# Mixing attention probabilities with the values two row tiles at a time in a four-layer graph network

### What is the reference?

```python
h = jnp.maximum(_layernorm(x), 0.0)
x = x + L1(h, adj)
# L1, D = 32, H = 8:
q, k, v = heads(h @ Wq.T + bq), heads(h @ Wk.T + bk), heads(h @ Wv.T + bv)
scores = jnp.einsum('bhnd,bhmd->bhnm', q, k) / math.sqrt(D)
scores = jnp.where(adj[:, None] == 0, -jnp.inf, scores)
w = softmax(scores, axis=-1)
out = jnp.einsum('bhnm,bhmd->bhnd', w, v)          # the mix
out = out.transpose(0, 2, 1, 3).reshape(b, n, e) @ Wo.T + bo
# L2: edge_score(a) = leaky_relu(einsum('bid,bjd->bij', h * a, h)), a chosen by
# adj == 1, 2, 3, 4 (elsewhere -9e15), softmax, then alpha @ h
```

### What does the change do?

- The mix takes a pair of row tiles. Each of its matmuls moves 2 x 128 columns, from two places of `attend_probs`, into 256 columns of the bank. Where the places are in descending order, the two tiles stand swapped in the bank, and `column_of` gives the column to the steps behind (the spread of the denominators, the output product).
- `attend_probs` has three places in place of two. Room for it comes from `ha` (scaled features of layer 2), which has one buffer and not two, and from `over`, which goes: the count of edge types writes into `mask[1]`.
- The orders of all engines and the bank table are new, and the passes begin at another point of the loop. The step `mix` occurs 4 times a graph, before 8 times.

```diff
 PE_ORDER = [
-    (2, "census"), (2, "edge", 2), (2, "edge", 0), (2, "edge", 3), (2, "edge", 1), (2, "edge_rest"), (1, "turn", 1, 0),
...
-    (1, "scores", 0, 2, 3), (1, "mix", 0, 0), (1, "mix", 0, 1), (1, "probs_turn", 0, 0, 2), (1, "probs_turn", 0, 2, 2),
...
+    (2, "edge_gather", 1), (2, "edge_gather", 0), (1, "scores", 0, 0, 1), (1, "scores", 0, 3, 0), (1, "scores", 0, 1, 1),
...
+    (1, "probs_turn", 0, 2, 2), (0, "project", 0, 0), (1, "scores", 1, 1, 1), (1, "scores", 0, 2, 3), (1, "mix", 0, 0),
...
+    (0, "project", 0, 1), (1, "spread", 0), (1, "mix", 0, 1), (1, "probs_turn", 1, 0, 0), (0, "peak", 0),
...
+    (1, "scores", 1, 3, 3), (1, "mix", 1, 0), (1, "probs_turn", 1, 2, 2), (1, "probs_turn", 1, 3, 2),
+    (1, "probs_turn", 1, 1, 3), (1, "probs_turn", 1, 0, 3), (1, "probs_turn", 1, 3, 3), (1, "probs_turn", 1, 2, 3),
+    (1, "spread", 1), (1, "mix", 1, 1), (1, "census"), (1, "output", 1), (1, "output", 0), (0, "gather", 0, 0),
...
 S_SLOTS = 6
-P_SLOTS = 2
+P_SLOTS = 3
...
-        ha = sb("ha", [P, 2, DC, N], F32)
-        over = sb("over", [P, NT * N], BF16)
+        ha = sb("ha", [P, DC, N], F32)
...
-            return divmod(last, NT), int(tile < P_SLOTS)
+            return (last // NT, last % NT // 2), int(tile < P_SLOTS)
+
+        def column_of(gr, t):
+
+            first = gr * NT + t // 2 * 2
+            return t if first % P_SLOTS < (first + 1) % P_SLOTS else t ^ 1
...
                     if name == "count_over_one":
+
+                        rest_passed.wait(act, graph - 1)
+                        edge_taken.wait(act, graph - 1)
                         adjc_copied.wait(act, graph)
-                        nc.scalar.activation(over[:, :], adjc[1][:, :, :].rearrange("p t n -> p (t n)"), ACT.Relu,
+                        nc.scalar.activation(mask[1][:, :, :].rearrange("p t n -> p (t n)"),
+                                             adjc[1][:, :, :].rearrange("p t n -> p (t n)"), ACT.Relu,
                                              bias=minus_one[:, :], accum_out=over_one[:, :]).then_inc(counted.sem, 1)
...
                     if name == "edge_mask":
                         edge_taken.wait(dve, graph - 1)
                         adjc_copied.wait(dve, graph)
+                        counted.wait(dve, graph)
                         type_mask(0).then_inc(edge_masked.sem, 1)
...
                     if name == "mix":
-                        gr, t = args
-                        if gr == 0 and t == 0:
+                        gr, pair = args
+                        if gr == 0 and pair == 0:
                             values_ready.wait(pe, graph)
                         for copies in (probs_copied[gr], probs_moved[gr]):
-                            copies.wait(pe, graph, *(step for step in copies.nth if step[-1] == t))
-                        if t == 0:
+                            copies.wait(pe, graph, *(step for step in copies.nth if step[-1] // 2 == pair))
+                        if pair == 0:
                             await_empty(pe, now, step)
                         bank = banks[bank_of["mix", gr, 0]]
+                        low, high = sorted((gr * NT + 2 * pair + a) % P_SLOTS for a in range(2))
                         for q in range(NT):
                             for hh in range(HPG):
                                 e = (gr * HPG + hh) * HD
-                                last = nc.tensor.matmul(bank[hh * HD:(hh + 1) * HD, t * P:(t + 1) * P], values[:, q, e:e + HD],
-                                                        attend_probs[:, (gr * NT + t) % P_SLOTS, hh, q * P:(q + 1) * P],
+                                mixed_rows = bank[hh * HD:(hh + 1) * HD, pair * 2 * P:(pair + 1) * 2 * P]
+                                last = nc.tensor.matmul(mixed_rows.rearrange("d (a n) -> d a n", a=2), values[:, q, e:e + HD],
+                                                        attend_probs[:, low:high + 1:high - low, hh, q * P:(q + 1) * P],
                                                         start=(q == 0), stop=(q == NT - 1))
                         last.then_inc(mixed[gr].sem, 1)
...
-                        turn(now, step, lambda t: rden_wide[:, t]).then_inc(rden_spread[gr].sem, 1)
+                        turn(now, step, lambda t: rden_wide[:, column_of(gr, t)]).then_inc(rden_spread[gr].sem, 1)
...
-                        project_nodes(now, step, heads, j, woT, divided).then_inc(output_filled.sem, 1)
+                        project_nodes(now, step, heads, j, woT, divided, column_of).then_inc(output_filled.sem, 1)
```

More of the change, by code:

```diff
@@ L44 @@
[L44 to L48, removed]
@@ L54 @@
[L54 to L58, removed]
@@ L59 @@
[L59 to L63, removed]
@@ L64 @@
-    (0, "gather", 0, 0), (0, "gather", 0, 1), (0, "gather", 0, 3), (1, "turn", 2, 1), (1, "turn", 2, 0),
-    (0, "gather", 0, 2),
+    (2, "edge_gather", 1), (2, "edge_gather", 0), (1, "scores", 0, 0, 1), (1, "scores", 0, 3, 0), (1, "scores", 0, 1, 1),
+    (2, "edge_gather", 2), (1, "scores", 0, 2, 0), (1, "scores", 0, 1, 0), (2, "edge_gather", 3),
+    (1, "probs_turn", 0, 0, 1), (1, "probs_turn", 0, 1, 1), (1, "probs_turn", 0, 2, 0), (1, "scores", 0, 0, 0),
+    (1, "probs_turn", 0, 1, 0), (1, "scores", 0, 1, 2), (1, "probs_turn", 0, 3, 0), (1, "scores", 0, 3, 1),
@@ new lines @@
+    (1, "scores", 0, 2, 2), (0, "turn", 0, 0), (1, "scores", 0, 0, 2), (1, "scores", 0, 1, 3), (1, "v", 0),
+    (2, "turn", 3, 0), (2, "turn", 3, 1), (1, "scores", 0, 2, 1), (1, "probs_turn", 0, 3, 1), (1, "probs_turn", 0, 0, 0),
+    (2, "project", 3, 3), (2, "project", 3, 2), (2, "project", 3, 1), (2, "project", 3, 0), (1, "probs_turn", 0, 1, 2),
+    (1, "scores", 0, 3, 3), (2, "target", 3), (2, "peak", 3), (1, "probs_turn", 0, 2, 1), (1, "probs_turn", 0, 0, 2),
+    (0, "turn", 0, 1), (1, "scores", 0, 3, 2), (1, "scores", 0, 0, 3), (1, "probs_turn", 0, 3, 3), (1, "scores", 1, 0, 0),
@@ new lines @@
+    (1, "probs_turn", 0, 2, 2), (0, "project", 0, 0), (1, "scores", 1, 1, 1), (1, "scores", 0, 2, 3), (1, "mix", 0, 0),
+    (0, "project", 0, 2), (1, "probs_turn", 0, 1, 3), (1, "probs_turn", 0, 0, 3), (0, "project", 0, 3),
+    (1, "probs_turn", 0, 3, 2), (1, "scores", 1, 2, 0), (1, "probs_turn", 0, 2, 3), (1, "scores", 1, 1, 0),
+    (0, "project", 0, 1), (1, "spread", 0), (1, "mix", 0, 1), (1, "probs_turn", 1, 0, 0), (0, "peak", 0),
+    (0, "target", 0), (1, "scores", 1, 0, 1), (1, "scores", 1, 3, 0), (2, "gather", 3, 2), (2, "gather", 3, 0),
@@ new lines @@
+    (1, "scores", 1, 2, 1), (1, "probs_turn", 1, 2, 0), (1, "probs_turn", 1, 1, 1), (1, "scores", 1, 0, 2),
+    (1, "probs_turn", 1, 1, 0), (1, "probs_turn", 1, 3, 0), (1, "scores", 1, 3, 2), (1, "scores", 1, 1, 2),
+    (2, "gather", 3, 3), (1, "probs_turn", 1, 2, 1), (1, "scores", 1, 3, 1), (1, "scores", 1, 2, 2),
+    (1, "scores", 1, 0, 3), (1, "probs_turn", 1, 0, 1), (1, "scores", 1, 2, 3), (2, "gather", 3, 1),
+    (1, "probs_turn", 1, 3, 1), (1, "probs_turn", 1, 0, 2), (1, "probs_turn", 1, 1, 2), (1, "scores", 1, 1, 3),
@@ new lines @@
+    (1, "scores", 1, 3, 3), (1, "mix", 1, 0), (1, "probs_turn", 1, 2, 2), (1, "probs_turn", 1, 3, 2),
+    (1, "probs_turn", 1, 1, 3), (1, "probs_turn", 1, 0, 3), (1, "probs_turn", 1, 3, 3), (1, "probs_turn", 1, 2, 3),
+    (1, "spread", 1), (1, "mix", 1, 1), (1, "census"), (1, "output", 1), (1, "output", 0), (0, "gather", 0, 0),
+    (0, "gather", 0, 1), (0, "gather", 0, 2), (1, "turn", 2, 0), (1, "turn", 2, 1), (0, "gather", 0, 3), (1, "edge", 2),
+    (1, "edge", 3), (1, "edge", 0), (1, "edge", 1), (1, "edge_rest"), (0, "turn", 1, 0), (0, "turn", 1, 1), (0, "qk", 0),
@@ L66 @@
+    (0, "qk", 1), (0, "qk", 3), (0, "qk", 2), (1, "edge_turn", 2), (1, "edge_turn", 1), (1, "edge_turn", 0),
+    (1, "edge_turn", 3), (0, "v", 1),
 ]
 DVE_ORDER = [
-    (3, "score_max", 3), (2, "rowmax", 0, 3, 1), (3, "z", 3), (2, "rowmax", 0, 0, 3), (2, "rowmax", 0, 3, 3),
-    (2, "probs_move", 0, 3, 1), (2, "rowmax", 1, 1, 0), (2, "rowmax", 0, 1, 3), (2, "probs_move", 0, 3, 2),
-    (3, "weigh", 3, 0), (3, "weigh", 3, 3), (3, "adj_apply", 3, 0), (2, "rowmax", 0, 2, 3), (3, "weigh", 3, 2),
@@ L72 @@
[L72 to L76, removed]
@@ L92 @@
-    (2, "edge_add", 0), (2, "stats", 3, 0), (2, "moments", 3), (1, "rowmax", 0, 2, 0), (1, "rowmax", 0, 2, 1),
-    (1, "probs_move", 0, 3, 0), (1, "values", 0), (1, "rowmax", 0, 1, 0), (1, "rowmax", 0, 3, 2), (1, "rowmax", 0, 0, 2),
-    (1, "rowmax", 0, 2, 2), (1, "rowmax", 0, 1, 2),
+    (2, "elu_merge", 1), (2, "elu_add", 1), (2, "stats", 1, 2), (2, "stats", 1, 3), (2, "moments", 1),
+    (3, "edge_take", 2), (3, "edge_take", 3), (3, "edge_take", 0), (3, "edge_take", 1), (3, "edge_rest"),
+    (3, "edge_max", 2), (3, "edge_max", 3), (3, "edge_max", 1), (3, "edge_max", 0), (3, "edge_slope", 2), (3, "edge_neg"),
@@ new lines @@
+    (1, "stats", 0, 2), (3, "edge_slope", 1), (3, "edge_slope", 3), (2, "lo", 0), (3, "edge_slope", 0), (2, "lo", 1),
```

(105 more changed lines are left out.)

50 lines of the change are left out of this document (removed), and 16 rows, old and new, of the table BANK_TABLE.

### What did one profiled run look like?

The page is one execution under the profiler, slowest core; times in us unless marked ns, Lnnn a source line. Parts: engine busy times, 40 slices in busy tenths (PEclk is TensorE's granted clock), DMA queues, the critical chain, the costliest instruction groups (busy, mean ns, idle before and its releaser), DMA issues. The chain is left out here.

```text
span 2999.9 us, 65689 instructions
## 1 busy us (share of the span) xinstructions
PE 2829.9 (94%) x21620; PEld 2160.5 (72%) x21620; DVE 2343.8 (78%) x6234; ACT 2271.9 (76%) x5250; POOL 349.1 (12%) x362
## 2 busy tenths in 40 slices
PE   5899999999999999999999999999999999999985
PEld 3677777777777777777777777777777787777764
DVE  3687788888778888778888778888778888778873
ACT  2788777888777888777888777888777888777872
POOL 1011110111110111110111110111110111110100
PEclk8999999999999999999999999999999999999997
DMA  2223221222221222221222221222221222221210
GB/s 74 71 72 85 72 85 40 68 77 84 70 84 38 66 77 84 70 84 38 66 77 84 70 84 38 66 77 84 70 84 39 66 77 84 70 84 41 58 64 8
DMA packets 223949, 204.74 MB, mean 68 GB/s; under 512 B 82304, under 2 KB 199296, under 8 KB 223872
## 3 DMA queue, kind: packets, MB, share of 16 engines
q1 hardware_dynamic: 221664, 201.66, 22.7%
q10 hardware_dynamic: 2208, 2.10, 0.2%
HBM read 103.03 MB, written 50.33 MB: 51 GB/s over the span
## 5 line engine op out<-in xcount | busy, mean ns | idle before, releaser
L831 ACT ACTIVATE row_scores<-row_scores,rowmin 128x512 f32<-128x512 f32 x1024 | 736.6, 729 | 34.0 <-DVE rowmin L1041 33.6
L1041 DVE CUSTOM_DVE_ANT_0 row_scores<-bank,mask 128x512 f32<-128x512 f32 x1024 | 674.6, 686 | 58.5 <-PE bank L1191 19.3
L1185 PE MATMUL bank<-ident,row_scores 128*128 128x128 f32 x4096 | 552.2, 275 | 4.8 <-DVE z_hi L968 2.8
L1185 PEld LDWEIGHTS bank<-ident,row_scores 128*128 128x128 f32 x4096 | 470.3, 141 | 89.2 <-issue 30.6
L840 ACT COPY attend_probs<-bank 128x512 f32<-128x512 f32 x768 | 420.0, 588 | 8.3 <-PE bank L1185 4.5
L718 POOL TENSOR_TENSOR rstd<-veps,minus_half 128x4 f32<-128x4 f32 x128 | 130.2, 1017 | 2518.3 <-DVE veps L952 2518.3
L1191 PE MATMUL bank<-ks,qs 96*128 96x512 f16 x1024 | 340.7, 382 | 7.1 <-DMA ks<-head_parts 4.0
L779 ACT ACTIVATE hs<-xs,norm_bias,rstd 128x256 f32<-128x256 f32 x384 | 199.0, 591 | 178.3 <-POOL norm_bias L721 178.3
L1279 PE MATMUL bank<-attend_probs,values 128*32 128x128 f32 x8192 | 268.2, 276 | 0.0
L1191 PE MATMUL bank<-wh,back_probs 128*128 128x257 f32 x1024 | 251.1, 389 | 9.9 <-DVE back_probs L984 9.9
L1191 PE MATMUL bank<-w_scored,hT 128*128 128x258 f32 x1024 | 251.5, 389 | 2.8 <-ACT hT L790 1.3
(11 more groups left out here) (105 smaller groups left out, 4544.6 us busy)
## 6 DMA issues: line engine op xcount, KB each, us to landing
adj_in<-in_adj SPq DMA_DIRECT2D x32, 1024.0 KB, 6.8
qs<-head_parts SPq DMA_DIRECT2D x192, 128.0 KB, 3.0
ks<-head_parts SPq DMA_DIRECT2D x192, 128.0 KB, 2.8
x_new<-in_x SPq DMA_DIRECT2D x32, 512.0 KB, 3.8
head_parts<-hi SPq DMA_DIRECT2D x64, 256.0 KB, 2.1
head_parts<-lo SPq DMA_DIRECT2D x64, 256.0 KB, 2.4
adjc<-adjc SPq DMA_DIRECT2D x32, 512.0 KB, 7.4
adjT<-adjT SPq DMA_DIRECT2D x32, 512.0 KB, 2.8
```

Of the source, the lines that this page charges most:

```text
L831: nc.scalar.activation(row_scores[:, slot], row_scores[:, slot], ACT.Exp, scale=-1.0, bias=rowmin[:, gr, n:n + 1], accum_out=row_den[:, gr ...
L1041: nc.vector.tensor_tensor_reduce(out=row_scores[:, slot_of(gr, hh, t)], in0=banks[bank_of["scores", gr, hh, t]][:, :], in1=mask[0][:, t], ...
L1185: last = nc.tensor.transpose(bank[:, t * P:(t + 1) * P], src(t), ident[:, :])
```

### How long did it take before?

| | before |
|---|---|
| time, median of 3 runs | 3000.3 us (2997.23 to 3004.21) |
| the profiled execution: its own time / its span | 3001.66 us / 2999.9 us |
| mean granted clock of TensorE | 0.987 |
| TensorE matmul busy | 2829.9 us (94%), 21,620 instructions |
| VectorE busy | 2343.8 us (78%) |
| ScalarE busy | 2271.9 us (76%) |
| GpSimd busy | 349.1 us (12%) |

### What was expected?

TensorE, busy 87.3 of 90.0 us a pass, was taken as the bound; mixes would save 26 to 35 us, new orders shift 16 us either way. It took 23 us off: 2977 us, 2948 to 3008 us 8 times in 10.

### Faster or slower?

The edit cost 0.8% of the run time.

The changed kernel takes 3025.47 us (median of 4 runs, 3023.05 to 3026.76) against 3001.55 us of the kernel before on the same chips: ratio 1.008, 95% interval 1.0063 to 1.0098. It is slower by 24 us where 23 us less were forecast.

The account below looks back on a forecast made before the run.

Parts of the forecast that it names:

- new orders may move that by half a microsecond either way: TensorE's idle time of 2.7 us a steady pass could shift by half a microsecond either way, 16 us in all.
- The first step: TensorE, busy 87.3 of 90.0 us a steady pass, bounds the kernel; its gains shorten the time unless new orders make it wait.
- What the mix gives: On TensorE a paired mix costs 1.74 us where two tiles cost 2.0 us; 26 to 35 us saved over 32 graphs.
- The third place should absorb: The first mix waits for copies of two row tiles; the third place in `attend_probs` should absorb this, copying engines having 17 to 19 us room.
- The mask for the type count and the removed second buffer lie off TensorE's path: Counting types into `mask[1]` and giving `ha` one buffer do not touch TensorE's path; no size was given.
- The strongest way to the other side: In-order engines meet uncopied probabilities or unfreed rows, losing 1.5 us more a pass: about 3018 us; slower overall had chance 0.17.
- Filling and draining stay alike: The filling and draining of the kernel stay as before the change; no size was given.

### Why was the prediction wrong?

**The main cause.** The kernel is 24 us slower because what TensorE saves by the wider mix comes back as waiting. In one steady pass its busy time fell from 87.3 to 86.6 us, and its waits grew from 2.7 to 3.9 us. That makes 0.55 us a pass, 17 us over 31 passes; the first seven passes lose 10 us beyond that, and the first graph began 2.5 us earlier. The largest part that a run shows is in VectorE's order: two mask operations now run beside GpSimd's power for layer 2's norm, which then takes 1.46 us in place of 1.02 us on the chain to the next transposes. With these two operations put two steps later and nothing else changed, the power took 1.02 us, the pass fell from 90.48 to 90.03 us and the kernel took 3011.6 us in place of 3025.5 us, 13.8 us less (9 us by the ratios to the kernel before).

The Trainium skill, "SBUF — State Buffer", section "Who interferes with whom", says that VectorE in its two-port modes and GpSimd share a pair of ports and that the one to issue second "fully blocks". The trace agrees with the order (the mask started 0.1 us ahead of the power), but the power ended 0.44 us late, less than the 0.58 us that were left of that mask operation. In which mode the mask operations ran, no run here shows.

**TensorE idles 2.7 us a pass, and "new orders may move that by half a microsecond either way": this step failed.** The waits grew by 1.2 us a pass: 0.7 us of the output product for the divided heads, 0.2 us ahead of the last pair, and 0.4 us behind GpSimd's power. The first step, that what TensorE gains in a pass is gained in the time unless the new orders make it wait, was argued from TensorE's 87.3 busy us of 90, and its condition didn't hold. In the attention stretch ScalarE is busy nearly without a gap too (52.4 of 53.4 us before), and the three engines hand row tiles to each other in fixed orders. With a product of 1.8 us moved behind the last pair to cover the wait for the divided heads, that wait went, 1.3 us more were waited for exponentials and copies ahead of the last pair, and the kernel took 3047.1 us.

**What the mix gives: the term was mis-sized.** The prediction held that 256 columns would go at the pace of the columns alone, 1.74 us a pair against 2.0 us, 26 to 35 us in all. A pair measures 1.86 us. With matmuls of 128 columns in the same new order, two mixes in a row measure 1.89 us, the pass 90.55 against 90.48 us and the kernel 3030.5 us, so the width is worth 0.07 us a pass, 2 us in all; the medians, 5 us apart, give an upper value. What a mix costs over its columns is mostly one start or end of about 0.12 us (1.86 less 1.74), and not something in each matmul. Against the kernel before, 0.53 us a pass is saved, 17 us in 32 graphs, as its mixes stood in six places and now in four. Two adjacent mixes of the kernel before, which held TensorE only 1.89 us, had shown this; the 2.0 us that the prediction took is twice a mix alone.

**"The third place should absorb" the later start of a pair: wrong.** With the orders of before and only pairs, three places and the smaller buffers the kernel took 3085.3 us and the pass 92.60 us, 2.7 us more than before. TensorE waited 1.2 us in it for copies ahead of two of its pairs. No copy waited for a mix to free a place, so the places were not short; the copies of the second tile were. So the laying anew of the orders wasn't incidental: it recovers 2.1 us a pass.

**"The mask for the type count and the removed second buffer lie off TensorE's path."** For these two it held as far as the waits show: TensorE waits 0.4 us for the scaled features as before, and VectorE doesn't wait for the count. But VectorE's own mask operations, which the new order moved, reach TensorE through GpSimd's power, 0.44 us a pass. The prediction counted VectorE's room and not what its operations do to a neighbour. The strongest way to the other side that it named was 1.5 us more waiting a pass for probabilities not yet copied or rows not yet freed. Such a wait ahead of a pair is 0.2 of the 1.2 us. Its number, 3018 us, is nearer than the one forecast, but for other reasons than those it gave.

**"Filling and draining stay alike": wrong.** From graph 0 to graph 7 the changed kernel loses 14.0 us, of which seven steady passes at 0.55 us explain 3.8 us; the other 10 us are partly made up by the first graph, which begins 2.5 us earlier. TensorE waits 10.9 us in seven passes for the stacked keys, before 4.0 us in one. In one of them, after a wait of 1.9 us, the granted clock of a stretch of 10 us was 0.83 and TensorE's busy time was 88.4 us in place of 86.6. These 6.9 and 1.8 us make 8.7 us. In six of the seven passes the write that these keys come from landed in 3.8 to 4.5 us in place of 2.3 or 2.4 us, each time while a block of instructions was fetched; before the change, and after it from graph 7 on, no block was fetched during this write. A later write of the kernel before that did meet such a fetch took 3.9 us too. That the fetch delays the write is read from the traces only; no run moved it. It fits that the kernel with the old orders and pairs waited 4.1 us in one pass, as before, while the kernels with the new orders waited 10.8 us or more.

**What stays open.** Which link sets the pace of the last quarter of the attention stretch. In the kernel with the product moved, two copies given from ScalarE to VectorE changed 3047.1 us to 3044.0 us with an unchanged pass, so ScalarE's load alone isn't shown to set it. With the count of types taken out of the stretch ScalarE waited 1.41 us for VectorE instead; that kernel took 3184 us because its order made VectorE wait 5.8 us elsewhere. With the masks moved the change is still slower than before by 12 us (ratio 1.0049). In that kernel's profiled execution the first seven passes take 13.1 us more than before and the 24 behind them 2.6 us more, while its first graph begins 3.7 us earlier and what follows the last of these passes is 2.2 us shorter. The new orders with single mixes were not run.

### What carries over to other kernels?

Before a matmul is widened, compare two adjacent narrow ones with one alone: if the second costs only its columns, the width buys no more than putting the two side by side. In an in-order pipeline that is full on two engines, as here, time saved on one of them can come back as waits, and joining two steps makes the first half wait for the operands of the second. In a new order look too at what runs beside each short operation of GpSimd on the chain, and read the first passes apart from the steady ones.

### What did the hardware show?

- GpSimd's power over 128x4 took 1.45 to 1.46 us beside VectorE's mask operations over 128x2048 of 2-byte numbers, in every kernel where they overlapped, and 1.01 to 1.02 us elsewhere, also beside other operations of VectorE.
- Four heads that write four strips of 32 partitions share TensorE almost fully: 32 records of 256 columns in 1.86 us, 58 ns each, where records that write all 128 partitions take 217 ns, 54 ns for a quarter.
- A wait of TensorE of 1.9 us, from 531.1 to 533.0 us, was followed by about 3.5 us, from 534 us on, in which the granted clock was 1.2 GHz. In the five passes in which this wait was 0.7 to 1.4 us, TensorE's busy time was the steady one within 0.2 us. The length of the wait doesn't decide it alone: with the masks moved, a wait of 2.2 us in the same place was followed by a granted clock of 1.00. The windows of 10 us in and behind it, with a mean granted clock of 0.83 and 1.00:
```profile
530.00:540.00 10.00, 8.10 (x34) 5.96 (x34) 6.37 (x18) 6.04 (x15) 0.20 (x1) 0.83 0.57 184
540.00:550.00 10.00, 10.00 (x65) 8.60 (x63) 7.31 (x24) 10.00 (x24) 7.24 (x5) 1.00 0.00 0
```
- In six passes a fetched block of instructions (0.02 MB) during a 256 KB write went with 3.8 to 4.5 us to landing in place of 2.3 or 2.4 us.
